# Sixteen-head attention layers: turns of sixteen equal steps with units by key carried over the seam

## The edit

A turn has 16 steps. In each there is one unit by query of batch t and one unit by key: steps 4 to 15 hold units 0 to 11 of batch t - 1, steps 0 to 3 of the next turn hold its units 12 to 15. The maxima are turned in step 2 and taken in two halves in steps 3 and 4. Both layers have one table of jobs. The projections move to steps 6, 7, 9 and 10, the values to 11, turning the sums to 9, the turned output to 12, the output product to 14, the sums to 12 and 14 and, of the batch before, to 3 and 6. Some waits on the side banks are put in terms of other events.

```diff
--- before.py
+++ after.py
@@ -1170,8 +1170,6 @@
 MASKED = -2.0 ** 100
 UNITS = HN
 LAG = 4
-STEPS = UNITS + LAG
-ARRIVE = 12
 
 
 class Heads:
@@ -1180,10 +1178,10 @@
 
 
 
-HEADS1 = Heads("h1", HD ** -0.5, True, False, {
-    "x": 4, "turn sums": 3, "turn normalised": 6, "project": [8, 12, 13, 16], "output": 8, "values": 17, "sums": [10, 14, 19]})
-HEADS2 = Heads("h2", 1.0, False, True, {
-    "x": 4, "turn sums": 3, "turn normalised": 6, "project": [7, 12, 14, 16], "output": 8, "values": 18, "sums": [10, 16, 17]})
+JOBS = {"maxima": 2, "x": 4, "project": [6, 7, 9, 10], "values": 11, "turn sums": 9, "turn normalised": 12, "output": 14,
+        "sums": [12, 14, 3, 6], "arrive": 12}
+HEADS1 = Heads("h1", HD ** -0.5, True, False, JOBS)
+HEADS2 = Heads("h2", 1.0, False, True, JOBS)
 
 
 def heads_layer(nc, a, x, ident, zeros, hw, mix, hold, slots_y, later_loads=None):
@@ -1380,8 +1378,6 @@
                     pe.wait_ge(v_ready, t)
                     if now:
                         pe.wait_ge(split_ready, t * 4 + 4)
-                    else:
-                        pe.wait_ge(x_ready, t - 2)
                     for gp in range(2):
                         for g in range(2):
                             for qt in range(TB):
@@ -1407,9 +1403,7 @@
                             pe.wait_ge(const_set, 4)
                         pe.wait_ge(xt_ready, t + 2)
                         pe.wait_ge(ctx_in[1 - j], ((t + 1) // 2 if isinstance(t, int) else (t - j) // 2 + j) * 16 + 16)
-                    if n == 1 and last_:
-                        pe.wait_ge(x_ready, t - 1)
-                    elif n == 1 and before:
+                    if n == 1 and before:
                         pe.wait_ge(q_max_ready, t * 2)
                     if n >= 2:
                         pe.wait_ge(split_ready, (t + 1) * 4 + n - 1)
@@ -1439,7 +1433,9 @@
 
                 def turn_normalised():
                     pe.wait_ge(on_ready, (t - 1) * 2)
-                    if before:
+                    if ahead:
+                        pe.wait_ge(split_ready, (t + 1) * 4 + 4)
+                    elif before:
                         pe.wait_ge(q_max_ready, t * 2)
                     else:
                         pe.wait_ge(x_ready, t - 2)
@@ -1454,11 +1450,9 @@
                                                 start=True, stop=True)
                     last.then_inc(out_done, 1)
 
-                for k in range(STEPS):
-                    if k == 0 and before:
+                for k in range(UNITS):
+                    if k == jobs["maxima"] and before:
                         spread_maxima()
-                    if k == 1 and last_:
-                        sums(t - 2, j, 3)
                     if k == jobs["x"] and ahead:
                         transpose_x()
                     if k == jobs["turn sums"] and last_:
@@ -1471,26 +1465,31 @@
                         output()
                     if k == jobs["values"] and now:
                         values()
-                    if k in jobs["sums"] and before:
+                    if k in jobs["sums"]:
                         u = jobs["sums"].index(k)
-                        if u == 0:
-                            pe.wait_ge(v_ready, t)
-                            if last_:
-                                pe.wait_ge(on_ready, (t - 1) * 2)
-                        sums(t - 1, 1 - j, u)
-                    if now and k < UNITS:
+                        if u < 2 and before:
+                            if u == 0:
+                                pe.wait_ge(v_ready, t)
+                                if last_:
+                                    pe.wait_ge(on_ready, (t - 1) * 2)
+                            sums(t - 1, 1 - j, u)
+                        if u >= 2 and last_:
+                            sums(t - 2, j, u)
+                    if now:
                         if k == 0:
                             pe.wait_ge(split_ready, t * 4 + 4)
                         if k % 8 == 0:
                             pe.wait_ge(alone_ready, t * 2 + 1 + k // 8)
                         need(pe, sn_read, t * UNITS + k - 1)
                         scores_by_query(sn_ps[k % 2], j, k).then_inc(sn_done, 1)
-                    if before and k >= LAG:
-                        n = k - LAG
+                    if last_ if k < LAG else before:
+                        n = (k - LAG) % UNITS
                         if n == 0:
+                            pe.wait_ge(q_max_ready, (t - 1) * 2 + 1)
+                        if n == UNITS // 2:
                             pe.wait_ge(q_max_ready, t * 2)
-                        need(pe, p_ready, (t - 1) * UNITS + n - 1)
-                        scores_by_key(st_ps[n % 2], 1 - j, n).then_inc(st_done, 1)
+                        need(pe, p_ready, (t - 1) * UNITS + k - LAG - 1)
+                        scores_by_key(st_ps[n % 2], j if k < LAG else 1 - j, n).then_inc(st_done, 1)
 
             turns(pe, turn)
 
@@ -1518,8 +1517,8 @@
                             bias=b_low[:, 1 - n // 2, n % 2 * 2 + g:n % 2 * 2 + g + 1], scale=low[:, 1 - n // 2:2 - n // 2])
                     last.then_inc(high_ready, 1)
 
-                for k in range(STEPS):
-                    if k == 2 and last_:
+                for k in range(UNITS):
+                    if k == jobs["sums"][3] + 1 and last_:
                         keep_sums(t - 2, 1)
                     if k == jobs["x"] + 1 and ahead:
                         act.wait_ge(xt_done, t + 2)
@@ -1539,10 +1538,10 @@
                         nc.scalar.activation(v[:, j, :, :, 0:HD].rearrange("p t h d -> p (t h) d"),
                                              side[0][:, 0:TB * D].rearrange("p (n d) -> p n d", d=HD),
                                              ACT.Copy).then_inc(v_ready, 1)
-                    if before and k >= LAG:
-                        n = k - LAG
-                        act.wait_ge(st_done, (t - 1) * UNITS + n + 1)
-                        need(act, pv_done, (t - 1) * 4 + n // 4 - 1)
+                    if last_ if k < LAG else before:
+                        n = (k - LAG) % UNITS
+                        act.wait_ge(st_done, (t - 1) * UNITS + k - LAG + 1)
+                        need(act, pv_done, (t - 1) * 4 + (k - LAG) // 4 - 1)
                         nc.scalar.activation(p_t[:, n % 8], st_ps[n % 2][:], ACT.Exp, scale=hw.scale).then_inc(p_ready, 1)
 
             turns(act, turn)
@@ -1571,14 +1570,13 @@
                 norm_moments(nc, dve, norm, nb, x, b)
 
             def turn(t, j, ahead, now, before, last_):
-                def take_maxima():
-
-                    need(dve, st_done, (t - 1) * UNITS)
-                    for gp in range(2):
-                        dve.wait_ge(mt_done, (t - 1) * 2 + gp + 1)
-                        nc.vector.tensor_tensor(
-                            q_less[:, gp * 2:gp * 2 + 2, :], qk[:, 1 - j, 0, gp * 2:gp * 2 + 2, :].bitcast(F32),
-                            side[gp][:].rearrange("p (g s) -> p g s", g=2), ALU.add).then_inc(q_max_ready, 1)
+                def take_maxima(gp):
+
+                    need(dve, st_done, (t - 2) * UNITS + gp * 8 + 8)
+                    dve.wait_ge(mt_done, (t - 1) * 2 + gp + 1)
+                    nc.vector.tensor_tensor(
+                        q_less[:, gp * 2:gp * 2 + 2, :], qk[:, 1 - j, 0, gp * 2:gp * 2 + 2, :].bitcast(F32),
+                        side[gp][:].rearrange("p (g s) -> p g s", g=2), ALU.add).then_inc(q_max_ready, 1)
 
                 def normalise():
 
@@ -1629,11 +1627,15 @@
                 if isinstance(t, int) and t < 0:
                     arrive(0)
                     constants()
-                if before:
-                    take_maxima()
-                for k in range(STEPS):
-                    if now and k < UNITS:
+                for k in range(UNITS):
+                    if k == jobs["maxima"] + 1 and before:
+                        take_maxima(0)
+                    if k == jobs["maxima"] + 2 and before:
+                        take_maxima(1)
+                    if now:
                         gp, qt, hh = unit_of(k)
+                        if k == 0 and before:
+                            dve.wait_ge(max_steps, t * 4)
                         dve.wait_ge(sn_done, t * UNITS + k + 1)
                         nc.vector.tensor_reduce(neg_max[:, qt, gp * 2:gp * 2 + 2, hh], sn_ps[k % 2][:], AX.X, ALU.max,
                                                 negate=True).then_inc(sn_read, 1)
@@ -1643,7 +1645,7 @@
                         norm.n = NORM_STEPS - 1
                         norm_apply(nc, dve, norm, nb, x, t + 1, xn[:, 1 - j])
                         norm.close()
-                    if k == ARRIVE and (not isinstance(t, int) or t + 2 < B):
+                    if k == jobs["arrive"] and (not isinstance(t, int) or t + 2 < B):
                         arrive(t + 2)
                     if k == jobs["turn sums"] + 1 and last_:
```

## The computation

```python
# heads layers 1 and 2 (16 heads of 8), per batch b of 8, S = 256, D = 128
def mha(h, ctx, Wq, Wk, Wv, Wo, mask=None):      # h = layernorm(x)
    q, k, v = split_heads(h @ Wq, 16), split_heads(ctx @ Wk, 16), split_heads(ctx @ Wv, 16)
    s = q @ k.T * scale                          # (256, 256) per head
    if mask is not None: s = where(mask == 0, -inf, s)   # first of the two layers
    p = softmax(s)
    return x + merge_heads(p @ v) @ Wo           # biases in the second layer
```

## Where the time went without the edit

| what | number |
|---|---|
| median of three runs | 1615.65 us |
| time of the profiled execution | 1617.33 us |
| its span | 1615.3 us |
| mean granted TensorE clock | 0.822 |
| TensorE busy | 1103.3 us (68%) |
| VectorE busy | 870.2 us (54%) |
| ScalarE busy | 619.6 us (38%) |
| GpSimd busy | 567.4 us (35%) |

### Its profile

The page is one execution under the profiler, slowest core; times in us unless marked ns, Lnnn a source line. Parts: engine busy times, 40 slices in busy tenths (PEclk is TensorE's granted clock), DMA queues, the critical chain, the costliest instruction groups (busy, mean ns, idle before and its releaser), DMA issues. The chain is left out here.

```text
span 1615.3 us, 26143 instructions
## 1 busy us (share of the span) xinstructions
PE 1103.3 (68%) x7472; PEld 889.6 (55%) x7473; DVE 870.2 (54%) x2643; ACT 619.6 (38%) x1127; POOL 567.4 (35%) x717
## 2 busy tenths in 40 slices
PE   3366419489999519858888726999999877513860
PEld 1255319367777418836566514888878765303650
DVE  2367524377666322257677477777777225431433
ACT  1211103335555302325555516777777523201320
POOL 1011142332221033342322038677776501144226
PEclk9655559699999759969999957999999988756985
DMA  7100011600000001200000020000000012001212
GB/s 237 25 20 17 5 38 55 222 11 11 7 7 1 5 26 41 60 21 11 11 6 4 1 86 1 1 1 0 0 1 1 1 48 80 5 29 46 60 54 72
DMA packets 57991, 53.64 MB, mean 33 GB/s; under 512 B 18321, under 2 KB 53681, under 8 KB 56626
## 3 DMA queue, kind: packets, MB, share of 16 engines
q1 hardware_dynamic: 52370, 29.49, 6.4%
q10 hardware_dynamic: 1440, 14.71, 2.2%
q0 software_dynamic: 4096, 8.40, 1.8%
HBM read 38.83 MB, written 13.63 MB: 32 GB/s over the span
## 5 line engine op out<-in xcount | busy, mean ns | idle before, releaser
L1806 POOL TENSOR_SCALAR pk_ones_y<-pk_iota,pk_y_t 128x128 f32<-128x128 f32 x256 | 228.1, 909 | 94.8 <-DVE pk_y_t L1975 94.8
L1546 ACT ACTIVATE h_p_t<-h_st_ps 128x512 f32<-128x512 f32 x256 | 149.8, 601 | 154.6 <-PE h_st_ps L1360 152.8
L1638 DVE TENSOR_REDUCE h_neg_max<-h_sn_ps 128x2 f32<-128x512 f32 x256 | 171.8, 687 | 51.0 <-PE h_sn_ps L1350 48.5
L1320 POOL CAST h_k_alone<-h_qk 32x512 fp32r<-32x512 f32 x128 | 77.9, 609 | 265.8 <-PE h_st_ps L1360 222.9
L1350 PE MATMUL h_sn_ps<-h_k_alone,h_qk 128*128 128x256 f32 x512 | 140.3, 363 | 20.4 <-DVE h_neg_max L1638 17.5
L1360 PE MATMUL h_st_ps<-h_q_less,h_k_alone 128*128 128x256 f32 x512 | 127.7, 335 | 4.2 <-ACT h_p_t L1546 4.2
L1350 PEld LDWEIGHTS h_sn_ps<-h_k_alone,h_qk 128*128 128x128 f32 x512 | 93.2, 200 | 41.6 <-DVE h_neg_max L1638 25.6
L1846 PEld LDWEIGHTS pk_g_ps<-pk_by_token,pk_ones_y 128*128 128x128 f32 x1024 | 115.6, 192 | 0.4
L1846 PE MATMUL pk_g_ps<-pk_by_token,pk_ones_y 128*128 128x64 f32 x1024 | 115.2, 275 | 0.0
L1836 PE MATMUL pk_d_ps<-pk_xn_t,pk_down 128*128 128x256 f32 x384 | 91.2, 395 | 14.2 <-ACT pk_acts L1874 14.2
L1360 PEld LDWEIGHTS h_st_ps<-h_q_less,h_k_alone 128*128 128x128 f32 x512 | 88.9, 192 | 19.4 <-ACT h_p_t L1546 11.4
(11 more groups left out here) (408 smaller groups left out, 2426.0 us busy)
## 6 DMA issues: line engine op xcount, KB each, us to landing
f_w<-in_f_w ACTq DMA_DIRECT2D x4, 2048.0 KB, 10.0
f_w<-in_f_w ACTq DMA_DIRECT2D x1, 4096.0 KB, 12.2
slots_x<-all_zeros SPq DMA_DIRECT2D x1, 2560.0 KB, 13.1
f3e_xs<-slots_x SPq DMA_DIRECT2D x40, 64.0 KB, 1.8
slots_y<-f3e_ys SPq DMA_DIRECT2D x40, 64.0 KB, 1.6
h_ctx_t<-in_ctx_t SPq DMA_DIRECT2D x16, 128.0 KB, 2.4
f0e_xs<-slots_x SPq DMA_DIRECT2D x24, 64.0 KB, 1.8
slots_y<-f0e_ys SPq DMA_DIRECT2D x24, 64.0 KB, 1.6
```

Of the source, the lines that this page charges most:

```text
L1320: last = nc.gpsimd.tensor_copy(k_alone[rows, j, gp * 2:gp * 2 + 2, hh, :], qk[rows, j, 1, gp * 2:gp * 2 + 2, :])
L1546: nc.scalar.activation(p_t[:, n % 8], st_ps[n % 2][:], ACT.Exp, scale=hw.scale).then_inc(p_ready, 1)
L1638: nc.vector.tensor_reduce(neg_max[:, qt, gp * 2:gp * 2 + 2, hh], sn_ps[k % 2][:], AX.X, ALU.max, negate=True).then_inc(sn_read, 1)
L1806: last_one = nc.gpsimd.tensor_scalar(out=ones_y[:, j, 1, group, :], in0=iota[:], scalar1=y_t[:, 1, group:group + 1], scalar2=None, op0=ALU ...
```

## Expected

TensorE was taken as busy 144.25 of 147 us in the first layer, 118.94 of 140 in the second. Stalls less gains, +27 - 3 and +27 - 16, made +35 us, lowered to +31: 1647 us, range 1622 to 1667.

## Timing with the edit

The kernel now needs 2.3% more time.

The change made the kernel slower: 1653.98 us median (1652.5 to 1656.16) against 1616.6 us (1615.46 to 1619.14) for the kernel before on the same chip, a ratio of 1.023 with a 95% interval of 1.0211 to 1.0249. That is 37.4 us more. The profiled execution took 1654.96 us, its span is 1652.8 us.

What follows compares the result with a forecast made beforehand.

Steps and rivals of the forecast that it cites:

- 54 us of waits: Full turns, both layers: TensorE idle 2.6 us before values, 1.6 before turned output; some 27 us per layer.
- 19 us of gain: Seams of both layers: mixed steps and maxima no longer holding TensorE save 3 us in the first, 16 in the second.
- 4 us of waiting caught up: Both layers together: jobs that follow catch up some of the waiting, so +35 us was lowered to +31 us.
- the second wait: Step 12, turned output: TensorE waits for split 3, ending 2.5 us after step 11's unit, 1.6 us idle.
- the time from a unit by query to its reduce: Start of the chain to split 2, from step 10's unit: 0.93 us, read from 433.77 to 434.70.
- a chain on VectorE: Between step 10's reduce starting and split 2 ending: 0.68 + 1.06 + 0.87 us for reduce, normalising and split.
- two units of TensorE: TensorE's only work while split 2 is pending, from step 10's unit: two units of 0.47 us each.
- The prediction's strongest case for the other side: Splits 2 and 3 ready when asked, stalls below 1 us a turn, second layer's idle gone: about 1603 us; faster 0.16.

## Looking back

### Why the prediction was right, and where its terms were off

The main cause of the slowdown (1616.6 to 1654.0 us) is the placing of two small jobs of TensorE in the turn of sixteen steps. VectorE "splits" the result of each of a turn's four projections (splits 0 to 3) and so frees the PSUM bank that holds it. TensorE, which works in program order, came to the values job one step after split 2 was due, and to the turned output one step after split 3; VectorE does each only after the reduce (the row maxima) of its step, which needs TensorE's last unit by query. TensorE stood for these splits for 38.9 us in the two layers, and 0.3 us before the change. With these two jobs and the output product one step later, the turning of the sums one step earlier and everything else of the change kept, the waits fell to 9.5 us and the kernel took 1594.7 us, 1.3% less than the kernel before, which took 1614.9 us beside it. So the sixteen-step turn itself costs nothing.

The direction and the mechanism were right. The prediction said that split 2 would be ready only after a reduce and the normalising, and split 3 only after one more reduce, and that TensorE would stand for both in each full turn (a turn that has all jobs, five in each layer). The trace shows these two waits at these places. With the normalising alone taken out of the chain the first wait fell from 2.08 to 1.10 us in the first layer and the kernel took 1634.5 us. With only the values job moved, a step later, most of the sum stayed (32.3 us) and gathered at the other job, 2.5 us in place of 1.1, and the kernel took 1638.0 us: what counted most was when VectorE came to the last split. With such a wait planted in the layout of twenty steps, in the first layer alone, that kernel went from 1614.9 to 1631.1 us.

The total, 37.4 us against a forecast of 31, is near partly by luck, because terms of the sum were off in opposite directions. The forecast was 54 us of waits, less 19 us of gain, less 4 us of waiting caught up. Measured were 38.6 us more of these waits, 9.3 us less of other standing, 18.9 us more of TensorE being busy, and 11.2 us of earlier starts.

- The waits were oversized. The prediction had 2.6 and 1.6 us in a full turn and 54 us in all; measured were 2.1 and 1.1 us in the first layer, 2.3 and 1.3 in the second, 38.9 us in all. The term that was off most in a full turn is the time from a unit by query to its reduce. It was read as 0.93 us from a place where VectorE was held by another job (unit at 433.77, reduce at 434.70); where VectorE is free it is 0.65 us, in the trace before (unit at 436.50, reduce at 437.15) as after (471.33 and 471.98). That is 0.28 of the 0.5 us; the rest is mostly a chain on VectorE of 2.45 and not 2.61 us, and two units of TensorE that last 1.08 and not 0.94 us before it stands. Besides, the sum counted the second wait in the first two turns of each layer as well, some 6 us in all; these turns have no turned output, and there TensorE waited once, for 1.10 to 1.57 us.
- The clock was left out: the sum priced the waits at their own length. TensorE was busy for 18.9 us longer in the two layers' stretches (some 2.3 us of it, an estimate, for 24 matmuls that moved into the stretches). In the second layer the granted clock fell to 0.50 at the two waits of all five full turns, and a sums job then took 1.94 us for 1.07. Between the kernels with and without the waits, with the same matmuls in the stretches, busy time fell by 28.1 us and standing time by 29.5 us: about half the gain is time in which TensorE was at work. The Trainium skill, page "TensorE: Matmul & The Clock Gate", section "HAM oscillation — how this bites in real kernels", describes waits of about 3 to 5 us for a DMA that recur in every tile and slow TensorE anew each time. This trace agrees in kind, with waits for VectorE, and they are shorter than that page's: 2.31 and 1.33 us. The Trainium skill, same page, section "Terms", puts the penalty at about the throttled time multiplied by the part of the clock that is missing. By that rule, as an estimate from the length of the stretch and its mean granted clock, the second layer lost 213.5 x 0.14 - 190.5 x 0.07 = 16.6 us more to the clock than before. The busy time rose by 10.2 us, and the measurement decides; part of the half-clock time TensorE was not busy anyhow (0.73 of 2 us from 742 to 744 us).
- The gain of the new layout was put at 3 us in the first layer and 16 in the second. With the waits removed the stretches from first to last reduce changed by +0.4 and -9.8 us against the kernel before. In the first layer there was next to nothing to gain, as TensorE was already busy for 187.7 of 196.5 us.
- An earlier start was not foreseen. The first reduces come 6.6 us and 4.6 us earlier; 2.4 of the 6.6 us were there before the layer began, and the kernel with the planted wait, which has the old layout, shows them too (297.9 against 300.2 us for VectorE's first addition to x). The rest is the layout. Before, three of the first batch's four splits stood behind the arrival of the next batch on VectorE, which waited for data until 314.90 us and let the splits go on at 316.26; with the projections in steps 6 to 10 and the arrival in step 12 all four are issued first, the last at 313.52 us. In the second layer the order is the same, three splits behind the arrival before (702.33 us) and none after.

The account closes to half a microsecond: 29.3 us more standing and 18.9 us more busy, less 6.6 and 4.6 us of earlier starts, is 37.0 us, against 37.5 us between the spans of the two profiled executions.

The prediction's strongest case for the other side was that VectorE would be ahead by the time it was asked. It was not: in a full turn of the first layer VectorE had been idle for 1.09 us before the reduce of step 10, since it too depends on TensorE's unit. Being lightly loaded did not make it early. That is why VectorE's busy share (53%) said nothing about this cost.

That the clock fell because of the waits is supported by what followed their removal: the second layer's granted clock went from 0.86 to 0.92 with one wait shortened, 0.91 with the two gathered into one, 0.96 with most of them gone. Not all of the longer busy time is the clock. In the turns of the first layer whose clock stayed at 1.00 TensorE was busy for 26.75 us with the waits and 26.22 us without them, over the same jobs; at some 0.5 us in each of ten full turns that would be 5 of the 28.1 us, an estimate. What makes these 0.5 us was not looked into.

### What to carry to other kernels

When steps of a software pipeline are packed closer, list for each job which engine's result it needs and what that engine has to do first. Here a consumer one step behind its producer stood still, because the producer came after a job that needed the consumer engine's own last unit. Two steps between them took most of the wait away (38.9 to 9.5 us), not all: in the second layer 1.03 us a turn was left. Move all the consumers of one chain together, since moving one let the wait gather at the next. Price such waits of TensorE above their own length: here, taking 29.5 us of standing away made the two stretches 57.6 us shorter.

### What the runs showed of the hardware that was not expected

Waits of only 2.31 and 1.33 us within 5 us, with 1.19 us of TensorE work in a window of 4 us, were followed by about 10 us at a granted clock of 0.50. Nor did it take two waits. With only the values job moved, the first layer had a single wait of 2.52 to 2.62 us in each of its five full turns, and the sums job behind it took 1.87 to 1.94 us in all five. The change itself, with 2.08 and at most 1.10 us there, kept the clock at 1.00 in three of these five turns. With the waits mostly gone, the second layer kept the full clock from 730 us of the span to its end, though TensorE was still idle for some 13% of that time in many small gaps: 8.1 to 9.3 us busy of each 10.
